# Attention ring of a gated cross-attention block: GpSimd forms the remainder of the normed input, and TensorE's steps stand in another order

**Trace summary.** The page is one execution under the profiler, slowest core; times in us unless marked ns, Lnnn a source line. Parts: engine busy times, 40 slices in busy tenths (PEclk is TensorE's granted clock), DMA queues, the critical chain, the costliest instruction groups (busy, mean ns, idle before and its releaser), DMA issues. The chain is left out here.

```text
span 1664.2 us, 50836 instructions
## 1 busy us (share of the span) xinstructions
PE 1465.3 (88%) x16928; PEld 1198.7 (72%) x16928; DVE 1409.7 (85%) x3262; ACT 1158.7 (70%) x2289; POOL 970.6 (58%) x1478
## 2 busy tenths in 40 slices
PE   3899999999999999999999999999739999999990
PEld 3677677676767667676767767677429999999990
DVE  3688988988888898888889888888857899999973
ACT  3677777777777777777777777777626777767750
POOL 3566566566566656666665666566320566666666
PEclk9999999999999999999999999999858999999995
DMA  3124512211221121122112112211013899999987
GB/s 102 52 90 122 166 65 66 93 63 63 78 80 63 63 95 63 63 76 82 63 63 94 64 63 73 85 63 59 33 48 116 284 321 317 322 314 315 322 280 216
DMA packets 137543, 210.47 MB, mean 126 GB/s; under 512 B 16624, under 2 KB 69872, under 8 KB 137456
## 3 DMA queue, kind: packets, MB, share of 16 engines
q1 hardware_dynamic: 106736, 142.29, 26.5%
q0 software_dynamic: 12288, 33.57, 6.6%
q10 hardware_dynamic: 18432, 33.56, 5.5%
HBM read 125.47 MB, written 83.89 MB: 126 GB/s over the span
## 5 line engine op out<-in xcount | busy, mean ns | idle before, releaser
L596 DVE TRANSPOSE_TENSOR_REDUCE part_max<-ST 128x16 f32<-128x512 f32 x512 | 320.9, 683 | 35.1 <-PE ST L843 31.3
L425 ACT ACTIVATE probs_t<-ST 128x512 f32<-128x512 f32 x512 | 264.3, 603 | 32.1 <-PE ST L858 32.1
L870 PE MATMUL PO<-probs_t,v_aug 128*32 128x128 f32 x4096 | 194.0, 285 | 67.6 <-ACT probs_t L425 47.5
L870 PEld LDWEIGHTS PO<-probs_t,v_aug 128*32 128x32 f32 x4096 | 89.6, 109 | 160.0 <-ACT probs_t L425 142.6
L1203 POOL DMA_INDIRECT first<-eo_d,code x128 | 125.5, 980 | 133.1 <-DMA eo_d<-eo 78.5
L336 POOL TENSOR_TENSOR k_rot<-k_cos,k_sin 128x256 f32<-128x256 f32 x64 | 47.0, 734 | 244.5 <-DVE k_sin L634 244.5
L466 ACT ACTIVATE at_hi<-F 128x512 fp32r<-128x512 f32 x64 | 38.2, 597 | 189.9 <-PE F L890 189.9
L1326 PE MATMUL GU<-we_hi,s_hi 128*128 128x256 f32 x512 | 155.3, 303 | 0.0
L1203 POOL DMA_INDIRECT second<-eo_d,code x128 | 122.6, 958 | 42.4 <-issue 31.7
L1327 PE MATMUL GU<-we_hi,s_lo 128*128 128x256 f32 x512 | 144.9, 283 | 0.0
L1328 PE MATMUL GU<-we_lo,s_hi 128*128 128x256 f32 x512 | 144.9, 283 | 0.0
(11 more groups left out here) (155 smaller groups left out, 5510.9 us busy)
## 6 DMA issues: line engine op xcount, KB each, us to landing
eo_d<-eo ACTq DMA_DIRECT2D x128, 256.0 KB, 3.9
x_in_sb<-x SPq DMA_DIRECT2D x64, 256.0 KB, 2.8
c_in_sb<-ctx_t SPq DMA_DIRECT2D x64, 256.0 KB, 2.9
xr_sb<-x SPq DMA_DIRECT2D x64, 256.0 KB, 4.1
x_d<-x SPq DMA_DIRECT2D x64, 256.0 KB, 4.2
xn_d<-xn SPq DMA_DIRECT2D x64, 256.0 KB, 4.3
raw<-xn_d SPq DMA_DIRECT2D x64, 256.0 KB, 4.4
xr<-x_d SPq DMA_DIRECT2D x64, 256.0 KB
```

The costliest lines, as they stand in the source:

```text
L425: act.activation(probs_t[:, b, i].rearrange("p j q -> p (j q)"), ST[i][:], ACT.Exp) \
L596: dve.tensor_reduce(part_max[:, i, 0], ST[i][:].rearrange("p (c l) -> p c l", l=32), AX_X, ALU.max, apply_transpose=True).then_inc(M["part ...
L870: last = pe.matmul(PO[32 * j:32 * j + 32, i * SEQ:(i + 1) * SEQ], v_aug[:, n.par, b, head], probs_t[:, b, i, j], start=True, stop=True)
```

**Starting point.**

| what | before |
|---|---|
| measured time, median of 3 (lowest, highest) | 1663.25 us (1663.19, 1664.76) |
| time of the profiled execution, its span | 1666.03 us, 1664.2 us |
| busy over the span: TensorE, VectorE, ScalarE, GpSimd | 88%, 85%, 70%, 58% |
| busy in 600 to 900 us of the span (ring): TensorE, VectorE, ScalarE, GpSimd | 275.5, 267.8, 224.2, 182.6 us |
| granted TensorE clock in 600 to 900 us, share of full | 1.00 |
| ScalarE copy `xt_hi`, 128x512, mean | 598 ns |
| GpSimd subtraction `q_rest`, 128x512, mean | 1286 ns |
| VectorE subtraction `xt_lo`, 128x512, mean | 692 ns |
| `xt_lo` operations in 600 to 900 us | 16 |

**Task.**

```python
# attention: 16 heads of 16, window of 64 to either side
q = rope(layernorm(x) @ wq.T); k = rope(ctx @ wk.T); v = ctx @ wv.T
scores = q_h @ k_h.T * sqrt(16), masked to |i - j| <= 64
x = x + tanh(g_xattn) * (softmax(scores) @ v_h @ wo.T + wo_b)
# experts: 16 of hidden size 128, top 2, capacity 16 of each sequence's tokens
p = softmax(layernorm(x) @ w_router)
y = sum over the two best e of p_e * (silu(z @ w_gate[e]) * (z @ w_fc[e])) @ w_proj[e]
x = x + tanh(g_ffn) * y          # z = layernorm(x), tokens past the capacity are dropped
```

**Modification.** VectorE's `input_rest` is removed. ScalarE copies F0 a second time, to `xt_raw`, a new name for the storage of `q_rest`, and GpSimd subtracts `xt_hi` from that at the head of the next step. TensorE's order changes: of the first sequence, the transposes `normed2_t` stand behind one values unit in place of two; of the second, `turn_max` stands ahead of the output projection in place of between its halves, `subtract_max` between these in place of behind them, and `inputs_t` behind one values unit in place of two. On VectorE `norm_stats` goes behind `shift_of` and `keep_logits`; on ScalarE `copy_out_t` of the first sequence goes behind `copy_normed2_t`.

```diff
--- before.py
+++ after.py
@@ -123,6 +123,7 @@
     q_rot = shared("q_rot", [P, KC, 2 * SEQ])
     q_head = shared("q_head", [P, KC, 2 * SEQ], F32R)
     q_rest = shared("q_rest", [P, KC, 2 * SEQ])
+    xt_raw = q_rest
     k_rot = shared("k_rot", [P, KC, 2 * SEQ])
     cos, sin = shared("cos_sb", [P, SEQ]), shared("sin_sb", [P, SEQ])
     band_f, before_f = shared("band_f", [P, SEQ]), shared("before_f", [P, P])
@@ -190,7 +191,7 @@
 
     names = ("consts_in wproj_in w_split gate_tanh setup_dve setup_pool tb_done "
              "ln_stats ln_aggr rstd_done off_done ve_done xn_done xb_done "
-             "tx_done xt_hi_done xt_lo_done ct_hi_done ct_lo_done qt_done kt_done v_done "
+             "tx_done xt_hi_done xt_raw_done xt_lo_done ct_hi_done ct_lo_done qt_done kt_done v_done "
              "q_scaled k_scaled q_rotated k_rotated q_head_done q_rest_done q_hi_done q_lo_done k_hi_done k_lo_done v_ready "
              "scores_done part_done turned_done neg_done shift_done shifted probs_done "
              "pv_done ot_copied o2_done rden_done att_done "
@@ -354,6 +355,14 @@
                                q_head[:].rearrange("p k t -> p (k t)").bitcast(F32), ALU.subtract) \
                 .then_inc(M["q_rest_done"], 1)
 
+        def input_rest(n):
+
+            wait_for(pool, M["qt_done"], n.n)
+            pool.wait_ge(M["xt_raw_done"], (n + 1).n)
+            pool.tensor_tensor(xt_lo[:].rearrange("p k b t -> p (k b t)"), xt_raw[:].rearrange("p k t -> p (k t)"),
+                               xt_hi[:].rearrange("p k b t -> p (k b t)").bitcast(F32), ALU.subtract) \
+                .then_inc(M["xt_lo_done"], 1)
+
         def scale_of_norm2(n):
             pool.wait_ge(M["ln2_aggr"], (n + 1).n)
             wait_for(pool, M["xn2_done"], n.n)
@@ -391,6 +400,8 @@
                 place_of(quad(s, 9))
 
         def step(s):
+            if (s + 1).real:
+                input_rest(s + 1)
             if (s - 2).real:
                 scale_of_norm2(s - 2)
             if (s - 1).real:
@@ -436,6 +447,11 @@
             act.wait_ge(M["tx_done"], (n + 1).n)
             act.activation(xt_hi[:].rearrange("p k b t -> p (k b t)"), F0[:], ACT.Copy).then_inc(M["xt_hi_done"], 1)
 
+        def input_copy(n):
+            act.wait_ge(M["xt_hi_done"], (n + 1).n)
+            wait_for(act, M["xt_lo_done"], n.n)
+            act.activation(xt_raw[:].rearrange("p k t -> p (k t)"), F0[:], ACT.Copy).then_inc(M["xt_raw_done"], 1)
+
         def context_head(n):
 
             wait_for(act, M["v_done"], n.n)
@@ -541,11 +557,12 @@
             if s.real:
                 for i in range(4):
                     exp_unit(s, 0, i)
-                copy_out_t(s, 0)
             if s.beyond == 0:
                 weight_heads(8, 10)
             if (s - 2).real:
                 copy_normed2_t(s - 2)
+            if s.real:
+                copy_out_t(s, 0)
             if (s + 1).real:
                 key_head(s + 1)
                 query_head(s + 1)
@@ -566,6 +583,7 @@
                     exp_unit(s, 1, i)
             if (s + 2).real:
                 input_head(s + 2)
+                input_copy(s + 2)
 
         run(act, step)
 
@@ -618,13 +636,6 @@
                               rden[:, b].rearrange("p (h o) -> p h o", o=1).broadcast_to([P, HEADS, DK]), ALU.mult) \
                 .then_inc(M["att_done"], 1)
 
-        def input_rest(n):
-
-            dve.wait_ge(M["xt_hi_done"], (n + 1).n)
-            dve.tensor_tensor(xt_lo[:].rearrange("p k b t -> p (k b t)"), F0[:],
-                              xt_hi[:].rearrange("p k b t -> p (k b t)").bitcast(F32), ALU.subtract) \
-                .then_inc(M["xt_lo_done"], 1)
-
         def scale(n, a):
 
             F, qc, qs = {"q": (F0, q_cos, q_sin), "k": (F1, k_cos, k_sin)}[a]
@@ -790,12 +801,11 @@
             route_early(s)
             if s.real:
                 partial_max(s, 1)
-            if (s + 3).real:
-                norm_stats(s + 3)
-            if s.real:
                 shift_of(s, 1)
             if (s - 2).real:
                 keep_logits(s - 2)
+            if (s + 3).real:
+                norm_stats(s + 3)
             if (s - 1).real:
                 residual(s - 1)
             if s.real:
@@ -806,8 +816,6 @@
                 weight_rests(3, 7)
             if s.beyond == 0:
                 weight_rests(8, CH)
-            if (s + 2).real:
-                input_rest(s + 2)
             route_late(s)
 
         run(dve, step)
@@ -1000,10 +1008,10 @@
             if s.real:
                 subtract_max(s, 0)
                 values_unit(s, 0, 0)
-                values_unit(s, 0, 1)
             if (s - 2).real:
                 normed2_t(s - 2)
             if s.real:
+                values_unit(s, 0, 1)
                 values_unit(s, 0, 2)
                 values_unit(s, 0, 3)
                 scores(s, 1)
@@ -1011,22 +1019,23 @@
                 value_projection(s + 1)
             if (s - 2).real:
                 router(s - 2)
+            if s.real:
+                turn_max(s, 1)
             if (s - 1).real:
                 output_projection(s - 1, 0)
-            if s.real:
-                turn_max(s, 1)
+            if (s - 2).real:
+                logits_t(s - 2)
+            if s.real:
+                subtract_max(s, 1)
             if (s - 1).real:
                 output_projection(s - 1, 1)
-            if (s - 2).real:
-                logits_t(s - 2)
-            if s.real:
-                subtract_max(s, 1)
+            if s.real:
                 untranspose(s, 0)
                 values_unit(s, 1, 0)
-                values_unit(s, 1, 1)
             if (s + 2).real:
                 inputs_t(s + 2)
             if s.real:
+                values_unit(s, 1, 1)
                 values_unit(s, 1, 2)
                 values_unit(s, 1, 3)
             if quad(s, 8):
```

More of the change, by code:

```diff
@@ L1013, in step @@
                 router(s - 2)
-            if (s - 1).real:
-                output_projection(s - 1, 0)
             if s.real:
@@ L1018, in step @@
             if (s - 1).real:
-                output_projection(s - 1, 1)
+                output_projection(s - 1, 0)
             if (s - 2).real:
@@ L1023, in step @@
                 subtract_max(s, 1)
+            if (s - 1).real:
+                output_projection(s - 1, 1)
+            if s.real:
                 untranspose(s, 0)
                 values_unit(s, 1, 0)
-                values_unit(s, 1, 1)
             if (s + 2).real:
```

**Forecast.** It took TensorE, with the softmax chains that interrupt it, to bound the ring, VectorE nearly as full. Gains of 0.5 us a step over 62 steps, 31 us, led to 1634 us, range 1616 to 1657 us.

**Outcome.** Run time went down by 1.3%.

| what | before | after |
|---|---|---|
| measured time, median of 4 (lowest, highest) | 1664.01 us (1663.19, 1667.4) | 1643.76 us (1641.44, 1646.02) |
| ratio to before, 95% interval | | 0.9874 (0.9855 to 0.9894) |
| time of the profiled execution, its span | 1666.03, 1664.2 us | 1641.44, 1639.3 us |
| busy in 400 to 940 us: TensorE, VectorE, ScalarE, GpSimd | 496.3, 481.9, 405.0, 330.1 us | 499.9, 481.9, 441.1, 375.4 us |
| length of a ring step | 18.12 us | 17.70 us |

The account below looks back on a forecast made before the run.

Parts of the forecast that it names:

- TensorE and the waits inside the softmax bound the ring: Ring: TensorE idle 24.5 us of 300, of which 15.9 are waits for exponentials and 4.5 waits for the shift.
- The second sequence: Second sequence's turn, subtraction and projection reordered: subtraction 0.4 us earlier, next scores 0.2 to 0.4 us earlier.
- The first sequence: First sequence's values units: transposes behind one unit cover some 0.3 us of the wait for exponentials.
- The cap: Steps with routing: VectorE is full between the first shift and the second maxima, which caps the gain; no size given.
- The sum: Both sequences' gains together: 0.5 us a step, over 62 steps 31 us.
- the move to GpSimd: Remainder taken off VectorE, 0.69 us and a 0.56 us wait: worth little directly; added ScalarE and GpSimd work stays hidden.
- The way to slower: ScalarE's output copy, second normed copy and attention head delayed: 0.3 us lost a step gives 1682 us; slower 0.08.

**Why the prediction was nearly right, and which term was mis-sized.**

**The main cause.** The kernel became 20.3 us faster (1664.0 to 1643.8 us, ratio 0.9874, interval 0.9855 to 0.9894) because the softmax chain of the second sequence comes round sooner and TensorE has work where it stood idle. That took two edits on two engines. With TensorE turning the maxima ahead of the output projection and taking half of the projection behind the subtraction, and VectorE taking its norm statistics behind the shift, and nothing else of the change, the kernel took 1645.9 us against 1665.0 beside it. With TensorE's part of this alone it took 1680.4 us against 1665.4, slower by 15 us; with VectorE's part alone 1657.0 against 1665.4. Separately the two sum to a loss of about 7 us, together they gain 19 us.

**That TensorE and the waits inside the softmax bound the ring: right.** A ring step shrank from 18.12 to 17.70 us. TensorE's time at the values units, busy and idle, fell by 0.73 us a step and its idle time ahead of the subtraction by 0.18; 0.29 more at the turn of the maxima and 0.18 at the earlier transposes went against it. But the prediction counted all waits for exponentials, 0.94 us a step, as what the new order acts on. Of these, 0.77 us stand ahead of the first values unit of the first sequence, where the change puts nothing, and they are 0.77 us in the changed kernel too; only the second sequence's 0.18 us went.

**The second sequence, put at 0.2 to 0.4 us a step: right.** The two edits alone, TensorE's turn and subtraction earlier against the projection and VectorE's statistics behind the shift, shortened the step by 0.32 us (18.12 to 17.80). The forecast had the subtraction 0.4 us sooner; the time from the end of the last maximum to the subtraction went from 2.04 to 1.50 us. What the forecast didn't say is that the order of VectorE decides the sign. It named the statistics only as something that stood ahead of the shift. With them left there, and TensorE's order new, the subtraction came 2.03 us behind the maxima, TensorE waited 18.9 us of 540 for the shift in place of 8.3, and VectorE waited up to 1.5 us for a projection that had become late.

**The first sequence, put at 0.3 us a step or 19 us: the mis-sized term.** With only the first sequence's transposes of the second norm moved behind one values unit (and the ScalarE copy beside them), the kernel took 1664.5 us against 1665.4, ratio 0.9995 with an interval over 1. The prediction had the transposes cover a part of the wait for exponentials. That wait, 0.77 us a step, stands ahead of the first values unit, so that work behind this unit can't reach it, and it stayed (28.4 us of 540 against 28.3 with the second sequence's). What they could fill is the slower start of the second unit, and they came too early for that: they write bank F2, which VectorE reads until it has formed `at_lo`, the remainder of the attention output, and TensorE waited 0.18 us a step for it. From the first values unit to the next scores the time went from 2.01 to 1.96 us, 0.05 in place of 0.3; without the wait for `at_lo` it would have been 0.23, as an estimate from these numbers. The cap that the prediction named without subtracting it, VectorE full up to the second maxima in steps with routing, took less: the stretch behind those scores became 0.02 us longer.

**A term that was missing.** Moving the input transposes of the second sequence in the same way was given no gain of its own. Both moves together gave 6.8 us (1658.2 against 1665.0), so by difference some 6 us are those of the second sequence; this move was not run alone, but the time from the second sequence's first values unit to the next scores fell from 2.26 to 2.17 us a step when it was added, which over 63 steps is 5.7 us.

**The sum.** It was 0.5 us a step over 62 steps, 31 us, which from 1663 us gives 1632; 1634 us was named. The second sequence's edits measured alone give 19.1 us and both moves of transposes 6.8; the whole order gave 21.7 us (1643.3 against 1665.0). That their sum is 4 us more than the whole can't be told from noise, since the intervals of 19.1 and of 21.7 reach 4 us to either side. Of the 31 us, the first sequence's 0.3 us a step is 19 and leaves 12 for the second. Measured, the first gave about 1 and the second 19, and the input transposes some 6 that no term had. The total was nearer than its terms, since a term too large stood beside one too small and one missing. The step length was also taken too short, 17.6 us, by counting the steps in a stretch; the first and last start of one operation give 18.12. The measured time lies inside the range of 1616 to 1657 us.

**That the move to GpSimd stays hidden and brings little: right.** With only the subtraction moved from VectorE to GpSimd, and ScalarE's second copy, the kernel took 1663.7 us against 1665.0 (ratio 0.999, interval 0.9978 to 1.0001), and the new order took 1643.3 us without the move and 1643.8 with it. With the move alone VectorE, the second fullest engine, lost an operation of 0.69 us and a wait of 0.56 us a step, and then waited 35.4 us of 540 for the next scores in place of 7.3: its time was freed just where it had nothing to do. In the changed kernel the remainder was complete 1.66 us before the projection that uses it.

**The way to slower, ScalarE's output copy and the second norm made late: no loss seen.** The delay itself came. In the changed kernel ScalarE waited 28.4 us of 300 for GpSimd's second norm, where it had no such wait before; in 540 us it was 50.2 us, against 26.0 with the new order and the subtraction left on VectorE, so that about half comes of the move. But ScalarE had slack: its wait for TensorE ahead of the attention head fell from 51.5 to 14.0 us of 300 at the same time.

**GpSimd's extra work did not slow VectorE.** The Trainium skill (GPSIMD Engine Reference, Specifications) has GpSimd share its SBUF interfaces with VectorE, with contention when VectorE works in a two-port mode or on two SBUF inputs. VectorE's maxima and its products for the rotation read PSUM and have at most one SBUF input, so by that rule they are spared unless they work in a two-port mode. The trace agrees that they are: GpSimd was busy 375.4 us of 540 in place of 330.1, and the maxima took 681 ns on the mean in place of 683. In the kernel before the product `q_cos` always ran while GpSimd was busy and `k_cos`, of the same form, never did; both took 681 ns. No run here shows a case in which the two contend. The same page (introduction) says that VectorE is roughly twice as fast at elementwise work; here the subtraction took 692 ns on VectorE, from PSUM, and 1280 ns on GpSimd, from SBUF, 1.85 times as long.

**What to carry to other kernels.**

Where two engines hand work to and fro and each keeps a fixed order, the side that is placed worse decides how fast a hand-over is: move both sides together, and be ready to see one of them alone make the kernel slower. A total of waits says nothing on where they stand. Before you put work into a wait, find in the timeline ahead of which instruction it stands, since work behind that instruction can't fill it. Filling a wait pays only if the other work is itself free at that moment, so look for what still holds its bank or its inputs. A full engine is no reason to take work from it at a point where it next waits for another engine.

**What the runs showed of the hardware.**

Ahead of the first weight load of a group of TensorE's instructions, the trace shows a gap of 0.2 us in which it names no releaser (`issue`). In the kernel before, 400 to 940 us, in the waits of the weight loads:

```profile
PEld F L884 <- issue: 12.9, 58, 0.2
PEld F L824 <- issue: 11.9, 60, 0.2
PEld F L890 <- issue: 11.7, 59, 0.2
```

These are the transposes of `out_t`, the projections and the other transposes, 0.2 us each time. On the matmuls' side the same three lines have no idle time (0.0 us); what the gap costs there, and what causes it, no run shows. In the kernel with both transposes moved, this gap ahead of `normed2_t` was up to 0.4 us long; there the matmuls' side names a releaser, VectorE's `at_lo`, for 0.2 us of it.
